# Three counts a tile instead of four in a top-k attention kernel, with half of the masks moved to ScalarE

**Profile.** The page is one execution under the profiler, slowest core; times in us unless marked ns, Lnnn a source line. Parts: engine busy times, 40 slices in busy tenths (PEclk is TensorE's granted clock), DMA queues, the critical chain, the costliest instruction groups (busy, mean ns, idle before and its releaser), DMA issues.

```text
span 1310.2 us, 21916 instructions
## 1 busy us (share of the span) xinstructions
PE 967.2 (74%) x6024; PEld 589.5 (45%) x6024; DVE 1110.3 (85%) x3157; ACT 1093.2 (83%) x1657; POOL 829.4 (63%) x2137
## 2 busy tenths in 40 slices
PE   6863276766777777777777777776777777789897
PEld 5642143443444444444444444443444444447676
DVE  4437999999999999999999999999999999967123
ACT  1256899999999999999999999999999999962310
POOL 3065776666777777777777777777777777750102
PEclk8767566666555565555555555666555555568898
DMA  5343011111111111111111111111111111300000
GB/s 179 106 126 110 1 17 18 18 18 18 17 18 17 18 18 18 17 13 15 17 18 18 18 18 18 18 18 17 18 13 15 17 18 28 72 2 9 7 1 17
DMA packets 74011, 37.36 MB, mean 29 GB/s; under 512 B 44653, under 2 KB 67202, under 8 KB 73866
## 3 DMA queue, kind: packets, MB, share of 16 engines
q1 hardware_dynamic: 73866, 35.78, 14.1%
HBM read 27.88 MB, written 7.87 MB: 27 GB/s over the span
## 4 chain that ended last, share of the span: by engine, by line
ACT 44%; PE 19%; DVE 16%; issue 12%; DVEq 3%; POOL 3%; POOLq 3%; DMA 0%; SPq 0%; ACTq 0%
ACT signs L806 35%; ACT arena L819 7%; PE ps L1081 7%; DVE cand L1499 4%; DVE y L1493 3%; PE ps L1189 3%; PE ps L1063 3%; DVE arena L1679 2%; PE ps L1066 2%; DVEq L1496 2%; DVE drop L1708 2%; ACT parts L828 1%; PE ps L1020 1%; PE ps L979 1%; POOL trial L569 1%
## 5 line engine op out<-in xcount | busy, mean ns | idle before, releaser
L806 ACT ACTIVATE signs<-arena,trial 128x1601 int8<-128x1601 f32 x512 | 832.0, 1644 | 31.9 <-DVE arena L1679 15.2
L1063 PE MATMUL ps<-qst,kst 74*128 74x256 bf16 (+1 forms) x832 | 318.5, 389 | 172.7 <-ACT arena L819 100.7
L1066 PE MATMUL ps<-ident_b,drop 128*128 128x128 bf16 (+1 forms) x1664 | 322.4, 296 | 0.0
L1499 DVE MAX8 cand<-y 128x8 f32<-128x228 f32 (+1 forms) x896 | 279.9, 383 | 10.9 <-issue 0.9
L819 ACT ACTIVATE arena<-ps 128x512 f32<-128x512 f32 (+1 forms) x448 | 227.0, 576 | 42.6 <-PE ps L1066 41.8
L1679 DVE TENSOR_SCALAR_CACHE_REDUCE arena<-ps,shift 128x1601 f32<-128x1601 f32 x128 | 240.4, 1878 | 15.7 <-PE ps L1115 9.2
L1066 PEld LDWEIGHTS ps<-ident_b,drop 128*128 128x128 bf16 (+1 forms) x1664 | 231.3, 139 | 44.8
L1493 DVE SCALAR_TENSOR_TENSOR y<-arena,trial 128x1601 f32<-128x1601 f32 x128 | 242.4, 1894 | 2.4
L1063 PEld LDWEIGHTS ps<-qst,kst 74*128 74x128 bf16 (+1 forms) x832 | 116.0, 139 | 256.8 <-ACT arena L819 132.9
L1081 PE MATMUL ps<-arena,V_all 128*9 128x256 f32 (+1 forms) x1664 | 218.4, 603 | 17.3 <-ACT arena L819 16.5
L1115 PE MATMUL ps<-kst,qst 72*128 72x512 bf16 (+1 forms) x512 | 184.5, 510 | 34.6 <-DVE arena L1679 34.5
(11 more groups left out here) (214 smaller groups left out, 1223.2 us busy)
## 6 DMA issues: line engine op xcount, KB each, us to landing
kst<-k_parts SPq DMA_DIRECT2D x192, 75.0 KB
k_parts<-arena SPq DMA_DIRECT2D x12, 400.2 KB, 3.1
arena<-in_ctxT SPq DMA_DIRECT2D x4, 800.5 KB, 6.2
arena<-in_ctx SPq DMA_DIRECT2D x4, 768.0 KB
qst<-q_parts SPq DMA_DIRECT2D x192, 12.0 KB
qst<-tops SPq DMA_DIRECT2D x128, 0.5 KB
V_all<-in_W SPq DMA_DIRECT2D x1, 1536.0 KB
q_parts<-drop SPq DMA_DIRECT2D x18, 64.0 KB, 1.6
```

What stands on the lines that cost most here:

```text
L806: act.activation(signs[:, k, :], S_at(g, k), ACT.Sign, bias=trial[:, col(t)], scale=-1.0, accum_out=sgn[r % 2][:, col(t)]).then_inc(s_cnt[ ...
L1063: pe.matmul(ps_x(x)[0:m, q:q + L], kst[0:3 * PART + 2, n % HR, c * P:c * P + m], qst[0:3 * PART + 2, n % HR, :], start=True, stop=False)
L1066: mm = pe.matmul(ps_x(x)[0:m, q + t * P:q + t * P + P], drop[h * QT + t][:, c * P:c * P + m], ident_b[:], start=False, stop=(t == QT - 1))
L1499: dve.max(cand[:, k, 8 * i:8 * i + 8], y[k % 2][:, i * SEG:e])
```

**Old kernel.**

| | before |
|---|---|
| median of 3 runs | 1308.99 us (1301.48 to 1310.45) |
| profiled execution, its own time | 1311.95 us |
| span of the profiled execution | 1310.2 us |
| TensorE (PE) busy | 967.2 us, 74% |
| VectorE (DVE) busy | 1110.3 us, 85% |
| ScalarE (ACT) busy | 1093.2 us, 83% |
| GpSimd (POOL) busy | 829.4 us, 63% |
| chain of waits that ended last | ACT 44%, PE 19%, DVE 16%, issue 12% |

**Task.**

```python
scores = jnp.einsum('bhqd,bhkd->bhqk', Q, K) / math.sqrt(d_k)
topk = max(1, int(TOPK_FACTOR * Lk))          # 800 of 1601
topk_scores, topk_idx = jax.lax.top_k(scores, topk)
sm = jax.nn.softmax(topk_scores, axis=-1)
attn = jnp.zeros_like(scores).at[b_idx, h_idx, q_idx, topk_idx].set(sm)
ctx = jnp.einsum('bhqk,bhkd->bhqd', attn, V)
...
x = x + _L0_xattn_ref(_layernorm(x, axis=-1), ctx_1024, ctx_1024, ...)
x = x + _L0_ffn_ref(_layernorm(x, axis=-1), ...)
```

**Patch.**

- The fourth round of counts, and the correction that belonged to it, are gone: ScalarE counts each tile three times. The constants of the two corrections that stay are other ones, and the trial aims at rank 7 instead of 8.
- After the third count GpSimd works out, instead of a new trial, an upper limit (`reach`) for the selection: the trial itself, or a value above it where the rank is below 4.
- In `order` the rank is no longer read from the last count alone: VectorE compares the 23 largest candidates with the trial (greater, and greater or equal), sums these marks, and adds half of the sum to the rank.
- Of the four masks of a group VectorE makes the first two. The other two are made by ScalarE as Relu(cut - 2^90 * score), with `cut` = 2^90 * threshold, after the first three exponentials. The masks now have a positive sign, and the identity matrix that TensorE uses for them has a negative one.
- The waits on the masks are split over two semaphores, and a few instructions change places.

```diff
@@ -45,11 +45,11 @@
 NSEG = 7
 SEG = NK // NSEG
 NV = 24
-AIM = 8
-LEAN = 0.2
+AIM = 7
 SHIFT = 0.5
 SLOPE = 1.0 / (2 * NK * 0.4)
-STIFF0, STIFF1 = 400.0, 600.0
+STEP0, STEP1, BEND, STIFF = 1.03, 0.937, 0.564, 800.0
+LEAST, STRETCH = 4.0, 1.0
 AIMED = float(NK - 2 * (TOPK - AIM))
 NP = NE // 2
 XC = 2
@@ -57,6 +57,8 @@
 XB = 3
 BISECT = 48
 BIG = 1e30
+STEEP = 2.0 ** 90
+AWAY = 1e6
 LOST = 1024.0
 MOST = P * (int(LOST) + 1)
 QSCALE = float(1.0 / np.sqrt(DH))
@@ -94,10 +96,13 @@
         heads_q = sb("heads_q", [P, NG * G * VD])
         cand = sb("cand", [P, G, NSEG * 8])
         top = sb("top", [P, G, NV])
-        hit = sb("hit", [P, G, NV - 1])
-        pick = sb("pick", [P, G, NV - 1])
+        hits = sb("hits", [P, G, 2, NV - 1])
+        hit, pick = (hits[:, :, i, :] for i in range(2))
         nxt = sb("nxt", [P, G])
         found, early, full, tied = (sb(n, [P, G]) for n in ("found", "early", "full", "tied"))
+        cut = sb("cut", [P, QT])
+        low, over = (sb(n, [P, G]) for n in ("low", "over"))
+        reach = sb("reach", [P, 2 * G])
         c_one4 = sb("c_one4", [P, G])
         rank = sb("rank", [P, G])
         seg8 = sb("seg8", [P, G])
...
@@ -590,45 +600,32 @@
                 gains(f_at, h)
                 pool.tensor_tensor(f_u[:], f_at[:, k], unit[:, c], ALU.mult)
                 pool.drain()
-                pool.tensor_scalar(gain[:], gain[:], 0.4, 2.2, ALU.max, ALU.min)
+                pool.tensor_scalar(gain[:], gain[:], 0.5, 1.8, ALU.max, ALU.min)
                 pool.drain()
                 for j in range(QT):
                     t = g * G + h * QT + j
                     pool.tensor_scalar(trial[:, col(t)], f_u[:, col(j)], gain[:, col(j)], trial[:, col(t)],
                                        ALU.mult, ALU.add).then_inc(s_thr[2], 1)
-                pool.tensor_tensor(slope[:, k], gain[:], unit[:, c], ALU.mult)
-                pool.drain()
-
-            def after_second(g):
-
-                pool.tensor_tensor(goal[:], trial[:, col(g * G, G)], unit[:, col(g * G, G)], ALU.add)
-                weigh(f_at[:], STIFF1)
+                pool.drain()
 
             def third_step(g, h):
 
                 pool.wait_ge(s_cnt[2], G * g + (h + 1) * QT)
-                c, k = col(g * G + h * QT, QT), col(h * QT, QT)
-                pool.tensor_scalar(f_off[:, k], sgn[0][:, c], -1.0, AIMED, ALU.mult, ALU.add)
-                pool.tensor_scalar(f_lo[:], sgn[0][:, c], LEAN - 1, AIMED * (1 - LEAN), ALU.mult, ALU.add)
-                pool.tensor_scalar(f_hi[:], sgn[0][:, c], -1 - LEAN, AIMED * (1 + LEAN), ALU.mult, ALU.add)
-                pool.drain()
-                gains(f_off, h)
+                c, q = col(g * G + h * QT, QT), col(h * QT, QT)
+                pool.tensor_scalar(f_up[:, q], sgn[0][:, c], -STRETCH, 2 * STRETCH * (LEAST - TOPK + NK / 2), ALU.mult, ALU.add)
+                pool.drain()
+                pool.tensor_scalar(f_up[:, q], f_up[:, q], 0.0, None, ALU.max)
+                pool.drain()
                 for j in range(QT):
-                    pool.tensor_scalar(f_u[:, col(j)], f_lo[:, col(j)], f_hi[:, col(j)], slope[:, col(h * QT + j)],
-                                       ALU.max, ALU.mult)
-                pool.drain()
-                pool.tensor_scalar(gain[:], gain[:], 0.4, 2.2, ALU.max, ALU.min)
-                pool.drain()
-                for j in range(QT):
-                    t = g * G + h * QT + j
-                    pool.tensor_scalar(trial[:, col(t)], f_u[:, col(j)], gain[:, col(j)], goal[:, col(h * QT + j)],
+                    t, k = g * G + h * QT + j, h * QT + j
+                    pool.tensor_scalar(reach[:, col(g % 2 * G + k)], f_up[:, col(k)], unit[:, col(t)], trial[:, col(t)],
                                        ALU.mult, ALU.add).then_inc(s_thr[3], 1)
 
             def judge(g):
 
                 pool.wait_ge(s_top, g + 1)
                 t4 = thr[:, col(g * G, G)]
-                pool.tensor_tensor(early[:], top[:, :, 1], trial[:, col(g * G, G)], ALU.subtract)
+                pool.tensor_tensor(early[:], low[:], trial[:, col(g * G, G)], ALU.subtract)
                 pool.tensor_tensor(full[:], seg8[:], t4, ALU.subtract)
                 pool.tensor_tensor(tied[:], nxt[:], t4, ALU.subtract)
                 pool.tensor_scalar(found[:], t4, 0.0, None, ALU.is_gt)
...
@@ -799,7 +794,7 @@
                 t = g * G + k
                 if r == 0:
                     if k == 0 and g >= 1:
-                        act.wait_ge(s_cnt[3], G * g)
+                        act.wait_ge(s_cnt[2], G * g)
                     act.wait_ge(s_ev, t + 1)
                 else:
                     act.wait_ge(s_thr[r], t + 1)
@@ -818,6 +813,17 @@
                 n, m = (XC, P) if j < XN - 1 else (KC - XC * j, KR)
                 act.activation(PT[h][0:m, XC * j:XC * j + n, :],
                                ps_x(x)[0:m, 0:n * L].rearrange("p (c q) -> p c q", c=n), ACT.Exp).then_inc(s_exp, 1)
+
+            def masks(g):
+
+                act.wait_ge(s_cut, g + 1)
+                if g >= 1:
+                    act.wait_ge(s_x, 2 * g * XN)
+                else:
+                    act.wait_ge(s_pout[0], stored(2))
+                for k in range(QT, G):
+                    act.activation(drop[k], S_at(g, k), ACT.Relu, bias=cut[:, col(k - QT)],
+                                   scale=-STEEP).then_inc(s_mska, 1)
 
             def copy_parts(g, h):
 
@@ -877,15 +883,13 @@
             input_deviation(3)
             counts(0, 2, 1)
             input_T(3)
-            counts(0, 3, 0)
-            counts(0, 3, 1)
 
             counts(1, 0, 0)
             key_first(3)
             score_deviation(3)
             counts(1, 0, 1)
             key_second(3)
-            for r in range(1, 4):
+            for r in range(1, 3):
                 counts(1, r, 0)
                 counts(1, r, 1)
 
@@ -898,20 +902,18 @@
                 counts(s - 1, 1, 1)
                 if s >= 3:
                     exps(s - 3, 0, 3)
+                    masks(s - 3)
                 if s >= 4:
                     heads_out(s - 4, 1)
                 counts(s - 1, 2, 0)
                 if s >= 3:
                     exps(s - 3, 3, 6)
-                counts(s - 1, 2, 1)
                 if s >= 3:
                     exps(s - 3, 6, 9)
-                counts(s - 1, 3, 0)
+                counts(s - 1, 2, 1)
                 if s >= 3:
                     exps(s - 3, 9, 12)
                     copy_parts(s - 3, 0)
-                counts(s - 1, 3, 1)
-                if s >= 3:
                     exps(s - 3, 12, 14)
                     heads_out(s - 3, 0)
 
...
@@ -942,6 +943,7 @@
 
             copy_parts(g - 2, 1)
             heads_out(g - 2, 1)
+            masks(g - 1)
             exps(g - 1, 0, 12)
             copy_parts(g - 1, 0)
             exps(g - 1, 12, 14)
@@ -950,6 +952,7 @@
             heads_out(g - 1, 1)
             gelu(0)
 
+            masks(g)
             exps(g, 0, 12)
             copy_parts(g, 0)
             exps(g, 12, 14)
@@ -1056,7 +1059,7 @@
                 if x >= XB:
                     pe.wait_ge(s_exp, emptied(x))
                 if j == 0:
-                    pe.wait_ge(s_msk, (n + 1) * QT)
+                    pe.wait_ge((s_msk, s_mska)[h], (g + 1) * QT)
                 for c in range(XC * j, min(XC * j + XC, KC)):
                     m = P if c < KC - 1 else KR
                     q = (c - XC * j) * L
...
@@ -1480,17 +1483,17 @@
             dve.wait_ge(s_sg, 1)
             by_t = lambda arr: arr[:, 0:H * QT].rearrange("p (h t) -> p t h", t=QT)
             dve.tensor_scalar(by_t(unit), sig[0], SLOPE, None, ALU.mult)
-            dve.tensor_scalar(by_t(nunit), sig[0], -SLOPE, None, ALU.mult)
-            dve.tensor_scalar(by_t(base), sig[0], SHIFT + SLOPE * AIMED, None, ALU.mult)
+            dve.tensor_scalar(by_t(nunit), sig[0], -SLOPE * STEP0, None, ALU.mult)
+            dve.tensor_scalar(by_t(base), sig[0], SHIFT + SLOPE * STEP0 * AIMED, None, ALU.mult)
             dve.tensor_scalar(by_t(trial), sig[0], SHIFT, None, ALU.mult)
             dve.tensor_scalar(by_t(shift), sig[0], SHIFT, None, ALU.mult).then_inc(s_st0, 1)
 
             def select(g, k):
 
                 t = g * G + k
-                dve.wait_ge(s_cnt[3], t + 1)
+                dve.wait_ge(s_thr[3], t + 1)
                 sc = S_at(g, k)
-                dve.scalar_tensor_tensor(y[k % 2][:], sc, trial[:, col(t)], sc, ALU.is_le, ALU.mult)
+                dve.scalar_tensor_tensor(y[k % 2][:], sc, reach[:, col(g % 2 * G + k)], sc, ALU.is_le, ALU.mult)
 
             def candidates(k):
                 dve.drain()
@@ -1506,15 +1509,22 @@
                     for k in range(G):
                         dve.max(top[:, k, 8 * i:8 * i + 8], cand[:, k, :])
                     if i == 0:
-                        dve.tensor_scalar(rank[:], sgn[1][:, col(g * G, G)], 0.5, TOPK - NK / 2 + 0.25, ALU.mult, ALU.add)
```

(80 more changed lines are left out.)

**Estimate beforehand.** It took VectorE, nearly full, as the loop's bound: 19 to 35 us less over some 29 periods, about 6 us less at each end, about 5 us back; 26 to 42 us less, so 1271 us (1243 to 1293, 8 in 10).

**Outcome.** Run time went up by 1.1%.

The changed kernel took 1321.03 us as the median of 4 runs (1317.46 to 1321.70), against 1305.88 us for the kernel before (1301.48 to 1310.45) on the same chip. The ratio is 1.011, with a 95% interval of 1.0064 to 1.0156: it is slower by about 1%. The time of the kernel before goes with the clock that TensorE was granted: of the 16 runs the one with a mean granted clock of 0.642 of full speed took 1301.71 us, and the four with 0.588 to 0.590 took 1314.12 to 1316.54 us. The four runs of the changed kernel had 0.641 to 0.645. So the loss is about 10 us against the usual run of the kernel before, and 16 to 20 us against its one run in that comparison that was granted the same clock.

What follows compares the result with a forecast made beforehand.

Steps and rivals of the forecast that it cites:

- That VectorE and ScalarE were both nearly full, so that ScalarE's counts alone could gain little: In the loop, VectorE 95% and ScalarE 97% busy; taking work from ScalarE alone gains at most 0.6 us a group.
- The prices of the operations: On VectorE, per group: 2.25 us removed; 1.3 us added for compares, reduction and small operations, plus 0.3 us for drains.
- That VectorE's waits would stay as they are, at most 0.5 us a group, or even vanish: VectorE's loop waits before evictions: period falls 0.65 us a group if they stay, 1.2 us to about 32.9 us otherwise.
- That ScalarE, down to about 31 us a group, would be out of the way: ScalarE in the loop: loses 6.44 us of counts, gets two 1.6 us passes, and stops being the limit.
- About 6 us at each end from a round of counts less: At the kernel's two ends, where ScalarE's rounds lie on the path, one round less gains about 6 us each.
- About 5 us back for the longer ordering and the masks at the end: At the two ends, the longer ordering and second mask pair, ahead of ScalarE's exponentials, cost about 5 us in all.
- The other side that was named, a tile that has to be bisected: A tile misses its rank; VectorE bisects it, estimated 150 us, about 1420 us; slower by over 1% had chance 0.07.

**Why the prediction was wrong.**

It forecast 1271 us, about 38 us less than the 1309 us of before; the change measured 1321 us. The main cause is that the loop's period did not follow VectorE's work. VectorE became lighter by 0.65 us a group, and its waits before the evictions, in which it moves the scores that TensorE makes, grew by 0.72 us a group, from 0.53 to 1.25; the period of a group went from 33.82 to 33.89 us. Where TensorE's granted clock was alike (0.55 to 0.65 of full speed) it went from 33.50 to 33.89 us.

- **That VectorE and ScalarE were both nearly full, so that ScalarE's counts alone could gain little: borne out, though not tested alone.** With three counts, the longer ordering on VectorE (its period less its waits before evictions was 34.34 us, 1.05 us more than before the change) and all masks left on it, the kernel took 1336.53 us, 25 us more than the kernel before (1311.53 us in the same comparison), although ScalarE had 6.4 us less to do in each group. The period that the forecast took for today's, 34.08 us, was that of one pair of groups in a stretch with a granted clock of 0.50; the average is 33.82 us, so it started 0.26 us a group, or 7 us over 29 groups, too high. That error counted against the gain; it is not what turned it into a loss.
- **The prices of the operations: right.** The forecast took 2.25 us a group off VectorE and added 1.6 us, 0.65 us net. VectorE's period less its waits before evictions went from 33.29 to 32.64 us, 0.65 us. The estimates for single operations were close: 345 ns measured for the reduction of 184 elements, 256 ns for a compare of 92. ScalarE's masks follow each other at 1.52 us (3.04 us for two; each is recorded with 1.62 us), about the 1.6 us assumed. The Trainium skill, in "VectorE: DVE Perf Modes", section on the TRN2 errata, gives (224 + elements) cycles at 1.2 GHz for a ScalarE pass within SBUF, an estimate of 1521 ns for 1601 elements. The trace agrees with it as the time from one pass to the next.
- **That VectorE's waits would stay as they are, at most 0.5 us a group, or even vanish: this is the step that failed.** The forecast removed two masks of 1.05 us and never asked what they had stood in front of. They filled the time in which TensorE, released by the second mask, makes three inputs of exponentials, adds the parts and computes the scores for the second eviction. That takes 5.1 us from the end of the mask; before the change VectorE had 5.9 us of work there, with the masks gone it had 4.1 us, and it waited 1.02 us in each group. With both masks back in their places that wait was gone, and with other work, VectorE's fourth select, put into the gap it was gone too. A relief that leaves a gap behind it is worth only what does not fall into the gap.
- **That ScalarE, down to about 31 us a group, would be out of the way: wrong too.** It was busy 175.7 us of 200, or 29.8 us a group, but its program now has places where it can only wait for TensorE: 2.18 us before it copies the summed parts and 1.17 us before the thirteenth exponential. Before the change one pair of counts of the fourth round stood between these two places, and another ran beside TensorE's product of weights and values. The change also moved that product behind three more inputs of exponentials on TensorE, so that the pair of counts left there ends before the product starts. How much of the stall comes from the missing counts and how much from this move was not tested. A second chain of waits closes through these stalls, almost as long as the first; it runs through GpSimd too, for whose verdict on a group TensorE waits 3.2 us when the first chain is relieved (1.2 us in the changed kernel). With VectorE's fourth select moved into its gap the period fell only to 33.63 us and the time to 1318.63 us. With TensorE's value product cut to 4 of 13 chunks instead, it stayed at 33.89 us and 1320.34 us. With both edits it fell to 32.75 us, VectorE's own work and 0.2 us of issue, and the time to 1292.41 us. So two chains, each long enough alone, withheld some 29 us. The last figure is of a kernel that leaves 9 of 13 chunks of the value product out; how much a kernel that computes everything would gain was not measured.
- **About 6 us at each end from a round of counts less: not found.** At the start the path does not run through counts: in the chain of the kernel before, from 81 to 115 us, it goes through TensorE's keys and values and their copies. The first mask came 4.0 us later (159.6 against 155.6 us); in five other kernels with the same three rounds it came between 156.2 and 160.2 us. In the changed kernel's trace one of the key products on that path took 4.68 us against 3.00 us. With one trace of the kernel before, how much of the 4.0 us is chance stays open. In the last groups VectorE's ordering of the last group but one began 39.6 us after the last eviction, against 39.7 us before: the path there runs through the residual and the norm, not through the counts.
- **About 5 us back for the longer ordering and the masks at the end: the size was right (4.4 us), but nothing stood against it.** In the last groups ScalarE's masks hold VectorE up twice, 4.64 us before it divides by the sums (it waits for the masks and for a copy that ScalarE makes behind them; there was no wait there before the change) and 6.67 us before it may write where their scores lay. From the last eviction to the end the kernel took 190.8 us against 186.4 us. With the masks of only the last three groups back on VectorE this was 186.9 us, and the time 1316.43 us.
- **The other side that was named, a tile that has to be bisected, did not occur:** the branch's passes are in no trace. The risk that did come true, a wait that grows where work has left, was not on the list.

The loss of 9.7 us between the two traces is thus 4.0 us up to the first mask, 1.3 us in the loop (969.5 against 968.2 us from the first mask to the last eviction) and 4.4 us behind it. The 1.3 us are against a trace of the kernel before in which more than half of the groups ran at a granted clock of 0.50; by its groups of 0.55 and above the loop would have lost some 10 us.

**What to carry to other kernels.**

Where an engine waits for little, ask of every operation that is to leave it what the operation covers: follow, from the release of the next engine to the next read of its result, how long the round trip takes and how much work is left to fill it. When two engines are both about 95% busy, as here, there can be several closed chains of waits of nearly equal length; relieving one alone then shows little (2.4 and 0.7 us here, 28.6 us together), so test the edits together before dropping either. Take the period over many groups, and set groups of a like granted clock against each other: one pair of pieces gave 34.08 us where the average was 33.82 us. Keep work that was spread onto a second engine for the loop out of the end, where that engine is the late one.

**What the runs showed that was not expected.**

The period stayed within 0.07 us (33.82 and 33.89 us) while what held it changed: an unchanged period is no sign that the same thing holds it. Before the change it was itself a mix of two limits: groups of 33.3 us at a granted clock of 0.55 to 0.65, in which VectorE did not wait for TensorE before an eviction, and groups of about 34.1 us at 0.50, in 12 of which, of 14, it waited 0.24 to 0.65 us before the third one, on a chain through ScalarE's counts. After the change the wait of 1.02 us before the second eviction was there at every clock from 0.55 to 0.65, and with the shorter value product at 0.50 too. A kernel with less for TensorE to do was not always granted a higher clock: the changed kernel had 0.641 over the span against 0.595 before, the one with the short value product 0.582. And an end that comes earlier for one engine is not an earlier end: with one of VectorE's passes, the fourth select, moved ahead, VectorE's last eviction came 7.3 us earlier (1121.8 against 1129.1 us) and ScalarE's last count 1.2 us earlier (1165.5 against 1166.7 us), and the span shrank by 1.5 us.
